# Self attention of a decoder kernel: from a head-group loop with masks for 128 rows to a head-group schedule with score products on 32-row quarters

**Profile.** How to read it: one execution, slowest core, us unless ns; L and a number is a source line. 1 busy time by engine, 2 the same in 40 slices (tenths; PEclk the granted TensorE clock), 3 DMA queues, 4 the chain that set the end, 5 groups by cost and what they waited for, 6 DMA issues and landing times. The chain is left out here.

```text
span 775.2 us, 15078 instructions
## 1 busy us (share of the span) xinstructions
PE 685.3 (88%) x4446; PEld 480.5 (62%) x4462; DVE 498.3 (64%) x1381; ACT 452.5 (58%) x1448; POOL 196.6 (25%) x262
## 2 busy tenths in 40 slices
PE   3899999988989999999646799999778999999998
PEld 1566666657446666666424477777545765768688
DVE  5888888895146656665798787787958870212223
ACT  1677777765355666557534488888736766243310
POOL 3444444420012221223221535344102220000000
PEclk9999999997899999999969699999969999999998
DMA  7200000000226565544000000000020000010101
GB/s 219 54 1 1 0 0 0 1 2 1 46 63 155 134 157 122 130 114 112 19 1 0 1 2 1 0 0 1 1 81 2 1 1 15 31 52 27 41 1 55
DMA packets 56081, 31.86 MB, mean 41 GB/s; under 512 B 2147, under 2 KB 54364, under 8 KB 56028
## 3 DMA queue, kind: packets, MB, share of 16 engines
q1 hardware_dynamic: 55307, 30.69, 15.6%
q10 hardware_dynamic: 720, 0.52, 0.2%
HBM read 20.07 MB, written 11.14 MB: 40 GB/s over the span
## 5 line engine op out<-in xcount | busy, mean ns | idle before, releaser
L573 POOL TENSOR_TENSOR self_kmask<-self_qk,headmask_s 128x512 f32<-128x512 f32 x64 | 66.0, 1061 | 78.0 <-DVE self_qk L517 78.0
L619 ACT ACTIVATE self_prob<-self_pS,self_mx 128x128 f32<-128x128 f32 x256 | 72.9, 369 | 21.8 <-DVE self_mx L521 21.3
L1354 DVE TENSOR_TENSOR eo<-ex_pE,b 64x512 f32 (+1 forms) x32 | 22.0, 689 | 90.3 <-PE ex_pE L1321 90.1
L897 POOL TENSOR_TENSOR wide_prob<-wide_prob,wide_rec 128x385 f32<-128x385 f32 (+1 forms) x48 | 41.9, 873 | 135.9 <-DVE wide_rec L849 135.9
L1336 ACT ACTIVATE ex_hT<-ex_pH,ex_b 128x512 f32<-128x512 f32 x64 | 41.5, 687 | 54.8 <-DVE ex_b L1347 41.4
L907 ACT ACTIVATE wide_prob<-wide_pS,wide_mx 128x77 f32<-128x77 f32 x256 | 61.1, 349 | 18.9 <-DVE wide_mx L842 18.6
L421 PE MATMUL self_pS<-self_kmask,self_qk 128*128 128x512 f32 x128 | 69.7, 627 | 2.6 <-POOL self_kmask L573 2.1
L619 ACT ACTIVATE cross_prob<-cross_pS,cross_mx 128x77 f32<-128x77 f32 x256 | 62.5, 337 | 11.2 <-DVE cross_mx L521 10.3
L1321 PEld LDWEIGHTS ex_pE<-w,ex_hT 128*128 128x128 f32 x512 | 58.3, 192 | 3.3 <-issue 3.3
L1321 PE MATMUL ex_pE<-w,ex_hT 128*128 128x128 f32 x512 | 58.3, 275 | 0.0
L1310 PE MATMUL ex_pH<-slotsT,w 128*128 (+1 forms) x128 | 56.2, 593 | 1.6 <-PEq L1129 1.6
(11 more groups left out here) (247 smaller groups left out, 1613.3 us busy)
## 6 DMA issues: line engine op xcount, KB each, us to landing
wide_mixed<-wide_mixed_hbm SPq DMA_DIRECT2D x16, 576.0 KB, 4.3
wide_mixed_hbm<-wide_made SPq DMA_DIRECT2D x10, 512.0 KB
w<-in_L_ffn_w_dram SPq DMA_DIRECT2D x16, 256.0 KB, 2.9
wide_mixed_hbm<-wide_made SPq DMA_DIRECT2D x6, 384.0 KB
x<-in_x_dram SPq DMA_DIRECT2D x4, 256.0 KB, 4.8
out_dram<-cb_res SPq DMA_DIRECT2D x4, 256.0 KB, 2.3
wide_mixed_hbm<-wide_made SPq DMA_DIRECT2D x6, 128.0 KB
wide_mixed_hbm<-wide_made SPq DMA_DIRECT2D x7, 104.0 KB
```

The costliest lines, as they stand in the source:

```text
L573: pool.tensor_tensor(kmask[:, p, own, :], k.unsqueeze(1).broadcast_to([128, HG, K]), m.headmask[:, own].unsqueeze(2).broadcast_to([128, HG ...
L619: ins = act.activation(prob[:, g % 2, i, 0:K], SC(g)[:, i, :], ACT.Exp, bias=mx[:, g % 2, i:i + 1])
L897: pool.tensor_tensor(heads(t, g), heads(t, g), rec[:, t % 2, own(g)].unsqueeze(2).broadcast_to([128, HEADS[g], C2]), ALU.mult).then_inc(s. ...
```

**Old kernel.**

| quantity | value |
|---|---|
| median of three runs | 777.54 us |
| the profiled execution's own time | 777.0 us |
| its span | 775.2 us |
| mean granted TensorE clock | 0.955 |
| busy PE / DVE / ACT / POOL over the span | 685.3 / 498.3 / 452.5 / 196.6 us |

**Task.**

```python
NUM_HEADS = 16                      # d_k = 128 // 16 = 8
Q, K, V = split_heads(x @ Wq), split_heads(x @ Wk), split_heads(x @ Wv)
Q, K = _rope(Q), _rope(K)
scores = jnp.einsum('bhqd,bhkd->bhqk', Q, K) / jnp.sqrt(jnp.float32(d_k))
scores = jnp.where(causal[None, None], scores, -jnp.inf)
attn = jax.nn.softmax(scores, axis=-1)
out = jnp.einsum('bhqk,bhkd->bhqd', attn, V)
return out.transpose(0, 2, 1, 3).reshape(B, S, D) @ Wo
```

**Change tried.** The self attention alone is done by a new function. The key mask tells only the four heads inside a 32-row quarter apart, so one 128x512 product per sequence serves all groups, and the scores of group g are a product over rows 32g to 32g+31. The score products of two groups are issued one behind the other, then the two causal mask products. There are three score buffers, four of the probabilities and their parts, and one of the weighed values; turning follows two groups behind the scores and weighing four behind, and a sequence leaves its last step one slot later. The rope sum, the normalising product, the residual add and the second and third parts of the values go from VectorE to GpSimd; the output projection and the values are first copied out of PSUM by ScalarE. The hardware loop is written out. The scale of the first rows is computed in one call at slot 16 in place of one step per group. One semaphore counts the row statistics of all stages. The later cross attention keeps the old function.

```diff
--- before.py
+++ after.py
...
-def row_stats(dve, m, sem, b):
-    dve.bn_stats(m.bn[:, b, :], m.x[:, b, :]).then_inc(sem, 1)
+def row_stats(dve, m, b):
+    dve.bn_stats(m.bn[:, b, :], m.x[:, b, :]).then_inc(m.s_stats, 1)
+def stats_done(dve, m, stage, n):
+    dve.wait_ge(m.s_stats, B * STATS_OF.index(stage) + n)
...
+def quarter_attention(nc, ctx, m, name, K, cross, loads=None):
+    s = Sems(nc, ctx, name, "xn xt xtc proj q km vp vf vx sc mx ex pt pt1 ptc pv red nrm ot otc y yc res "
+             + ("xb" if cross else "rope"))
+    wv, wo = (m.wv1, m.wo1) if cross else (m.wv0, m.wo0)
+    PSCALE = 2048.0
+    W = 3 * DK + 1
+    with ExitStack() as tmp, nc.Block() as block:
+        sb = lambda n, sh, dt=F32: tmp.enter_context(nc.sbuf_tensor(f"{name}_{n}", sh, dt))
+        pb = lambda n, sh, dt=F32: tmp.enter_context(nc.psum_tensor(f"{name}_{n}", sh, dt))
+        xn, xnT = sb("xn", [128, 2, 128]), sb("xnT", [128, 2, 128])
+        rot = sb("rot", [128, 2, 2, 128])
+        qk = sb("qk", [128, 2, 2, 128])
+        kmask = sb("kmask", [128, 2, HG, K])
+        vx = sb("vx", [128, 3, H, W], BF16)
+        vf, vr = sb("vf", [128, 2, H, DK]), sb("vr", [128, H, DK])
+        prob = sb("prob", [128, NG, HG, K])
+        p1, p2 = sb("p1", [128, NG, HG, 128], F16), sb("p2", [128, NG, HG, 128], F16)
+        mx = sb("mx", [128, 2, HG])
+        rec = sb("rec", [128, H])
+        raw, att, attT, y = sb("raw", [128, 128]), sb("att", [128, 128]), sb("attT", [128, 128]), sb("y", [128, 2, 128])
+        pS = [pb(f"pS{i}", [128, 512]) for i in range(3)]
+        pT = [pb(f"pT{i}", [128, HG, 128]) for i in range(2)]
+        pP, pX, pO = pb("pP", [128, 4, 128]), pb("pX", [128, 4, 128]), pb("pO", [128, 512])
+        XT, V, AT, Y = (pX[:, i, :] for i in range(4))
+        SC = lambda v: pS[v % 3][:, 0:HG * K].rearrange("p (a b) -> p a b", a=HG)
+        O = pO[:, 0:H * W].rearrange("p (h w) -> p h w", h=H)
+        heads = lambda x: x.rearrange("p (h w) -> p h w", h=H)
+        N = B + 4
+        group = lambda v: 0 <= v < NG * B
+        @block.tensor
+        def _(pe):
+            pe.wait_ge(m.s_causal, 2)
+            def score(v):
+                b, g = divmod(v, NG)
+                rows = slice(32 * g, 32 * g + 32)
+                wait(pe, s.q, b + 1)
+                wait(pe, s.km, b + 1)
+                wait(pe, s.ex, v - 2)
+                return pe.matmul(SC(v), qk[rows, b % 2, 0, :], kmask[rows, b % 2, :, :], start=True, stop=cross)
+            def scores(v):
+                if not group(v):
+                    return
+                if cross:
+                    score(v).then_inc(s.sc, 1)
+                elif v % 2 == 0:
+                    score(v)
+                    score(v + 1)
+                    for u in (v, v + 1):
+                        pe.matmul(SC(u), m.ident16[:, :], m.causal[:, :, :], start=False, stop=True).then_inc(s.sc, 1)
+            def turn(v):
+                if group(v):
+                    wait(pe, s.ex, v + 1)
+                    wait(pe, s.ptc, v - 1)
+                    for i in range(HG):
+                        ins = pe.transpose(pT[v % 2][0:K, i, :], prob[:, v % NG, i, :], m.ident[:, :])
+                    ins.then_inc(s.pt, 1)
+            def weigh(v):
+                if group(v):
+                    b, g = divmod(v, NG)
+                    wait(pe, s.ptc, v + 1)
+                    if g == 0:
+                        wait(pe, s.vx, 4 * b + 5)
+                        wait(pe, s.red, 2 * b)
+                    for i in range(HG):
+                        h = HG * g + i
+                        pe.matmul(O[:, h, :], p1[0:K, g, i, :], vx[0:K, b % 3, h, :], start=True, stop=False)
+                        ins = pe.matmul(O[:, h, :], p2[0:K, g, i, :], vx[0:K, b % 3, h, :], start=False, stop=True)
+                    ins.then_inc(s.pv, 1)
+            pe.wait_ge(s.xn, 1)
+            pe.transpose(XT, xn[:, 0, :], m.ident[:, :]).then_inc(s.xt, 1)
+            for t in range(N):
+                v = NG * (t - 1)
+                scores(v)
+                turn(v - 2)
+                weigh(v - 4)
+                if valid(t):
+                    wait(pe, s.xtc, t + 1)
+                    if cross:
+                        wait(pe, s.q, t)
+                        pe.matmul(pP[:, 0, :], m.wq1[:, :], xnT[:, t % 2, :], start=True, stop=True).then_inc(s.proj, 1)
+                    else:
+                        wait(pe, s.rope, 2 * t)
+                        for i in range(4):
+                            ins = pe.matmul(pP[:, i, :], m.wqk[:, i, :], xnT[:, t % 2, :], start=True, stop=True)
+                        ins.then_inc(s.proj, 1)
+                scores(v + 1)
+                turn(v - 1)
+                weigh(v - 3)
+                if valid(t):
+                    wait(pe, s.yc, t - 3)
+                    pe.matmul(V[0:K, :], m.ck[:, 0, t, :] if cross else xnT[:, t % 2, :], wv[:, :],
+                              start=True, stop=True).then_inc(s.vp, 1)
+                scores(v + 2)
+                turn(v)
+                weigh(v - 2)
+                if valid(t - 3):
+                    wait(pe, s.nrm, t - 2)
+                    wait(pe, s.vf, min(t + 1, B))
+                    wait(pe, s.yc, t - 3)
+                    pe.transpose(AT, att[:, :], m.ident[:, :]).then_inc(s.ot, 1)
+                scores(v + 3)
+                turn(v + 1)
+                weigh(v - 1)
+                if valid(t - 3):
+                    wait(pe, s.otc, t - 2)
+                    pe.matmul(Y, attT[:, :], wo[:, :], start=True, stop=True).then_inc(s.y, 1)
+                if valid(t + 1):
+                    wait(pe, s.xn, t + 2)
+                    wait(pe, s.vf, t + 1)
+                    pe.transpose(XT, xn[:, (t + 1) % 2, :], m.ident[:, :]).then_inc(s.xt, 1)
+        @block.vector
+        def _(dve):
+            def top(v):
+                if group(v):
+                    wait(dve, s.sc, v + 1)
+                    wait(dve, s.ex, v - 1)
+                    dve.tensor_reduce(mx[:, v % 2, :], SC(v), AX.X, ALU.max, negate=True).then_inc(s.mx, 1)
+            def rest(v):
+                if group(v):
+                    g = v % NG
+                    wait(dve, s.pt1, v + 1)
+                    wait(dve, s.pv, v - 3)
+                    dve.scalar_tensor_tensor(out=p2[0:K, g, :, :], in0=pT[v % 2][0:K, :, :], scalar=PSCALE,
+                                             in1=p1[0:K, g, :, :], op0=ALU.mult, op1=ALU.subtract).then_inc(s.ptc, 1)
+            normalise(dve, m, xn[:, 0, :], 0).then_inc(s.xn, 1)
+            for t in range(N):
+                v = NG * (t - 1)
+                if t == B:
+                    stats_done(dve, m, name, AHEAD)
+                if valid(t - 3):
+                    wait(dve, s.pv, 4 * (t - 2))
+                    wait(dve, s.nrm, t - 3)
+                    dve.reciprocal(rec[:, :], O[:, :, W - 1]).then_inc(s.red, 1)
+                    dve.tensor_reduce(heads(raw[:, :]), O[:, :, 0:3 * DK].rearrange("p h (j w) -> p h w j", j=3), AX.X,
+                                      ALU.add).then_inc(s.red, 1)
+                top(v)
+                rest(v - 3)
+                top(v + 1)
+                if valid(t) and not cross:
+                    wait(dve, s.proj, t + 1)
+                    wait(dve, s.q, t)
+                    dve.tensor_tensor(rot[:, 0, :, :], pP[:, 0:2, :], m.rope[:, 0, :, :], ALU.mult).then_inc(s.rope, 1)
+                    dve.tensor_tensor(rot[:, 1, :, :], pP[:, 2:4, :], m.rope[:, 1, :, :], ALU.mult).then_inc(s.rope, 1)
+                if t == 0 and not cross:
+                    first_stats(dve, m, 4, B)
+                rest(v - 2)
+                if t == 1:
+                    for step in range(2):
+                        scale_step(dve, m, B // 2 if cross else 4, B, step)
+                top(v + 2)
+                if valid(t + 1):
+                    wait(dve, s.xt, t)
+                    normalise(dve, m, xn[:, (t + 1) % 2, :], t + 1).then_inc(s.xn, 1)
+                rest(v - 1)
+                top(v + 3)
+                if valid(t - 4):
+                    wait(dve, s.res, t - 3)
+                    row_stats(dve, m, t - 4)
+                rest(v)
+                if t == 1:
+                    for step in range(2, SCALE_STEPS):
+                        scale_step(dve, m, B // 2 if cross else 4, B, step)
+                if t == B:
+                    row_scale(dve, m, 0, AHEAD, rms=cross)
+            stats_done(dve, m, name, B)
+        if loads is not None:
+            @block.sync
+            def _(sp):
+                loads(sp)
+        @block.gpsimd
+        def _(pool):
+            def pieces(t):
+                value, out = vf[0:K, t % 2, :, :], vx[0:K, t % 3, :, :]
+                wait(pool, s.vf, t + 1)
+                wait(pool, s.pv, 4 * (t - 2))
+                pool.tensor_copy(out[:, :, 0:DK], value).then_inc(s.vx, 1)
```

(132 more changed lines are left out.)

2 lines of the change are left out of this document (removed).

**Estimate beforehand.** No engine was taken as full; the chain exponent, next score pair, maximum, exponent was to set 8.4 us a slot. (9.48 - 8.4) x 15.5 = 17 us, less about 2: 777.5 - 15 = 762 us, range 754 to 772.

**Effect.** Run time went down by 0.73%.

The changed kernel took 772.12 us (median of ten runs, 770.01 to 773.10) beside 777.52 us for the kernel before: a ratio of 0.9927, 95% interval 0.9908 to 0.9945. That is faster, by 0.73%, and outside the range that was predicted, if only by 0.1 us.

A forecast was written before the change was run, and what follows sets the result against it.

The forecast's parts named there:

- No engine is full: Self attention: per 9.48 us slot (one batch row, four head groups) VectorE is busy 8.40 us, ScalarE 7.28, TensorE 8.98.
- VectorE's load: VectorE in the self attention: operations moved off it would take about 1.6 us from its 8.40 us a slot.
- the forecast's terms: Work VectorE loses per slot: normalising product 0.47, rope sum 0.43, value remainder 0.28, residual add 0.28 us, and a cast.
- The score pairs save 0.9 to 1.7 us of TensorE a slot: Score products paired on different 32-row quarters overlap; full overlap saves 1.7 us a slot, counted as 0.9 to 1.7.
- The strongest way to the other side: Quarter products run in turn, ScalarE waits for two per pair; chain 9.4 us a slot, about 781 us; no separate chance.
- ScalarE becomes the floor near 7.6 us: In a self attention slot ScalarE gains one copy of about 0.3 us and becomes the floor, near 7.6 us.
- The chain exponent, next pair, maximum, exponent: The remaining self attention chain: two pairs were estimated to cost 8.0 to 8.7 us a slot, taken as 8.4.
- The gain counts for 15.5 slots: The self attention saving per slot, 9.48 - 8.4 us, was multiplied by 15.5 slots, giving 17 us.
- The longer drain and the row scale in one stretch: End of the self attention: one more slot of lag and the undivided row scale give back about 2 us.
- the case that had 0.15: Whole kernel: a time within 1% of the kernel before, chance 0.15; slower by over 1% had 0.05.

**Why the prediction was wrong.**

The forecast was 762 us, between 754 and 772 us; the change gave 772.1 us, a gain of 5.4 us where 15 were forecast.

**Main cause.** The changed kernel is faster mainly because two score products on different 32-row quarters run at once: a pair takes 1.06 us where one 128-row product took 0.86 us. With the products issued one at a time, all else as changed, a slot took 9.90 us instead of 8.77 and TensorE never idled.

It gains less than it could because TensorE then waits 1.0 us in every slot. The wait closes a path through TensorE and VectorE: the score pair must end before VectorE can take its maxima; behind those, in VectorE's program, stand the normalising of the next rows and the second f16 part of an older group; that part frees the buffer for TensorE's second turning; and the next pair stands behind the turning. By the starts in the trace that is 1.49 us from the pair to the maxima, 0.61 to the normalising, 0.52 to the second part, 0.83 to the turning and 1.18 to the next pair, 4.63 us; the other half of the slot, 4.15 us, is TensorE's own work. A path through ScalarE is as long: exponentials of the same late group, first part, copy of the attention output, output projection, next pair. Moving that copy ahead of the exponentials and the normalising behind the second part took the wait from 1.00 to 0.47 us, the slot from 8.77 to 8.25 us and the kernel to 765.7 us (ratio to before 0.9836); each of the two moves alone left it at 771.8 and 771.6 us.

Point by point:

- *No engine is full; VectorE and TensorE pass waits to each other, and VectorE's load is what the change relieves by about 1.6 us a slot.* The load fell by 1.45 us (8.40 to 6.95), but part of that was not needed (the forecast's terms are 1.46 us and a cast that its rows don't show, 0.24 us in the trace). With the normalising product and the rope sum put back on VectorE, 0.7 us of work a slot, the kernel took 771.9 us, the slot 8.75 us: those two fell into time in which VectorE waited anyway. The other operations that moved were not tried. TensorE was nearer to full than the forecast took it: from 37 to 150 us before the change its waits on other engines come to 4.1 us in all.
- *The score pairs save 0.9 to 1.7 us of TensorE a slot.* Right: 2 x (2 x 0.86 - 1.06) = 1.3 us. The strongest way to the other side, quarters that run in turn, did not happen.
- *ScalarE becomes the floor near 7.6 us.* It did not. Its busy time in the slot was 6.98 us after 7.28 us, and it waited 0.84 and 0.94 us for maxima in each slot.
- *The chain exponent, next pair, maximum, exponent costs 8.0 to 8.7 us a slot; I take 8.4.* This is the step that failed. No row stood behind the 8.4 us, and the chain closed in no run. By rows of the runs I estimate it at 6.9 us, twice the 3.46 us from the end of the exponentials to the mask product (1.17), to the maxima (0.43), to the exponentials (0.72) and to their end (1.14). What set the slot was the order in which VectorE and ScalarE are told to work: 8.77 us by the two paths above, with the normalising and the second part of an older group on VectorE's and the copy on ScalarE's, none of which the chain contains. Also when VectorE's second part and the copy were both put ahead of the late group, and a slot took 9.02 us, it was another loop: exponentials of two groups, first part, second part, maxima, without TensorE.
- *The gain counts for 15.5 slots.* Also off. Between the first and the last steady reduction of the weighed values, which VectorE does once a slot, lie 13 slots, from 37.0 to 159.3 us before and from 36.7 to 150.3 us after: 9.41 and 8.74 us each, so 8.7 us in all against a forecast of 17. With slots of 8.4 us these 13 would have given 13 us; so about half of the 8 us that are missing is the slot, and half the number of slots and the 9.48 us of a single slot taken for all. The slots of filling and draining gain nothing.
- *The longer drain and the row scale in one stretch give back about 2 us.* Right: from that last steady reduction to the next stage it took 18.1 us before and 20.1 us after. With the scale spread over the four groups again the next stage began 2.1 us earlier, and the kernel took 769.3 us.

The sum closes in the traces: 8.7 us of steady slots, less 1.9 us at the end, plus 0.3 us at the start, is 7.1 us, and the first product of the next stage starts 7.1 us earlier (177.43 and 170.35 us). The medians differ by 5.4 us; the changed kernel's profiled execution was its fastest.

The chances, 0.80 on faster by over 1%, rested on the estimate of 8.4 us; the 0.73% fell to the case that had 0.15. What stays open: 128-row products in the new schedule were not run, and the hardware loop written out was not tried alone. From the run with single products, 9.90 us a slot, less 4 x (1.05 - 0.86) us, I estimate about 9.1 us for 128-row products in the new order; up to 0.3 of the 0.67 us that a slot gained may then be due to the rest of the change.

**What to carry to other kernels.**

When a change takes work off several engines at once, don't stop at the busiest engine: write down each engine's order of one period and follow every path that returns to its start, through waits and through program order alike; the longest sets the period. Issuing things in pairs makes the first of a pair late, so put nothing that the next pair needs behind its consumers. If two paths are equally long, undoing either alone shows nothing; test them together, and check that the new order doesn't close a third.

**What the runs showed of the hardware.**

**A lone 32-row product is dearer than a 128-row one when a 128-row product follows.** Issued singly, a 32-row f32 product of 512 columns was followed by the 128-row mask product 1.05 us later; the 128-row product before the change, 0.86 us later; a pair on two quarters, 1.06 us. The weight loader sat idle for 0.76 us ahead of the mask's weights behind 32-row products, and for 0.24 us behind 128-row ones. The Trainium skill, TensorEngine Tiling (Array Packing), section Key Properties, says that a change of the tiling mode drains TensorE; these traces agree, with about 0.2 us to the product behind, though no run separates the drain from other costs of a lone product. The Trainium skill, TensorE: Matmul & The Clock Gate, section The mechanism, says that products on different row groups run at the same time, and the 1.06 us of the pair beside the 1.05 us of one agree.

**One operation of VectorE took 0.60 or 0.34 us, by what GpSimd did beside it.** In the changed kernel the normalising of 128x128 f32 rows started 0.08 us ahead of GpSimd's subtraction in the making of the values' parts, and took 0.60 us. With VectorE's second part ahead of the maxima both cases stand in one run:

```profile
44.22 0.59 DVE L157 TENSOR_SCALAR self_xn<-x,mv,rstd 128x128 f32<-128x128 f32 x1
44.30 0.44 POOL L827 TENSOR_TENSOR self_vr<-self_vf,self_vx 128x128 f32<-128x128 f32 x1
...
53.05 0.44 POOL L827 TENSOR_TENSOR self_vr<-self_vf,self_vx 128x128 f32<-128x128 f32 x1
53.39 0.34 DVE L157 TENSOR_SCALAR self_xn<-x,mv,rstd 128x128 f32<-128x128 f32 x1
```

With the normalising product and the rope sum back on VectorE it started 0.26 us into the subtraction and took 0.34 us. The Trainium skill, GPSIMD Engine Reference, section Key points, says that the two engines share their interfaces to SBUF and get in each other's way when VectorE's instruction is in a 2-port mode or has two inputs from SBUF; the durations of 0.60 and 0.34 us agree with that, and no run shows the mode. The 0.26 us stood in one of the two equally long paths: where they were gone, in the run just named, the slot fell only from 8.77 to 8.75 us.

**The named releaser of a wait can be one that the instruction never waited for.** The wait before the second turning was put down to ScalarE's exponentials, which ended at 61.2 us, within 0.1 us of VectorE's part. With the copy moved, the same 1.00 us was put down to VectorE's part. The instruction's own semaphores, in the diff, rule those exponentials out: it waits only for those of the group that it turns, which had ended 1.5 us before the named ones began.
